# Attention and mixture-of-experts kernel: up weights and context laid out with the contracted dimension first, and the folds interleaved with the first group's work

### What is the reference?

```python
x = x + xattn(layernorm(x), ctx, itok, W_kvc, W_dq, W_uq, W_qr, W_uk, W_kr, W_uv, W_o)
x = x + moe(layernorm(x), w_gate, wi_0, wi_1, wo)          # 8 experts, top 2

# xattn: H, HD, R = 16, 128, 64; KVC, QC = 128, 192
kv_c = kv @ W_kvc;  q_c = q @ W_dq
q_nope = q_c @ W_uq;  q_rope = rope(q_c @ W_qr)            # 16 heads
k_nope = kv_c @ W_uk; v = kv_c @ W_uv;  k_rope = rope(kv_c @ W_kr)
scores = (q_nope . k_nope + q_rope . k_rope) * scale, masked by itok
out = softmax(scores) @ v;  return out @ W_o
```

### What was edited?

The host hands over W_uk, W_uv and W_uq transposed, the context of each group as 512 features x 256 tokens, and W_uq, W_qr and W_dq with their last 64 columns or rows doubled. The transposes of the weights and of the context, with VectorE's copies of the turned weights, are gone; the products of a fold are computed straight from the loaded tiles. High and low part of the context are taken from SBUF in one instruction each (1024 columns) in place of two from PSUM (512 columns). The context of the first group has its own tile. The setup and the prologue become one sequence (`PRO_NAMES`) over six PSUM banks (2 to 7), in which the folds of the heads stand between the steps of the first group; all 16 W_o slices have room at once, and the loads are issued in a new order. The order on ScalarE, VectorE and GpSimd follows; GpSimd issues its spare rows and list entries behind its first work. The diff, cut:

```diff
@@ -127,37 +127,37 @@
 
 
 
-BODY_NAMES = """pt00 pt01 pv00 pt02 pv01 x0 pt03 x1 pv02 qc pv03 c0 pt10 c1 qr00 pt11 kv pv10 pt12 qt00
+BODY_NAMES = """pt00 pt01 pv00 pt02 pv01 x0 pt03 x1 pv02 qc pv03 pt10 qr00 pt11 kv pv10 pt12 qt00
     qr01 pv11 pt13 pv12 qr10 qt01 pv13 kvc qr11 qt10 xt0 krt qt11 qa0 qa1 qa2 xt1 qa3 lg qa4 qa5 rk
     qa6 qa7""".split()
 OWN_KINDS = ("pt", "pv", "xt", "lg", "rk")
 
-PRO_NAMES = """x0 x1 qc c0 qr00 c1 qr01 qt00 kv qt01 qr10 kvc qr11 qt10 krt qt11 qa0 qa1 qa2 qa3 qa4 qa5
-    qa6 qa7""".split()
+PRO_NAMES = """x0 x1 kv qc kvc wa0 wa1 qr00 qr01 wa2 wa3 krt wa4 qt00 qr10 wa5 qt01 qr11 wa6 qt10 wa7 wa8
+    qt11 wa9 qa0 wa10 qa1 wa11 qa2 wa12 wa13 qa3 wa14 wa15 qa4 wb0 qa5 wb1 qa6 wb2 qa7 wb3 wb4 wb5 wb6 wb7
+    wb8 wb9 wb10 wb11 wb12 wb13 wb14 wb15""".split()
+PRO_SPLITS = """wkvc ctx wdq x0 x1 kv qc kvc wqr0 wqr1 wa0 wa1 wa2 wa3 krt wa4 qt00 wa5 qt01 wa6 qt10 wa7 wa8
+    qt11 wa9 qa0 wa10 qa1 wa11 qa2 wa12 wa13 qa3 wa14 wa15 qa4 wb0 qa5 wb1 qa6 wb2 qa7 wb3 wb4 wb5 wb6 wb7
+    wb8 wb9 wb10 wb11 wb12 wb13 wb14 wb15""".split()
 LAST_NAMES = [n for n in BODY_NAMES if n[:2] in OWN_KINDS]
 
 TURN_AT = {n[:2] + n[3]: i % 3 for i, n in enumerate(n for n in BODY_NAMES if n[:3] in ("pt0", "pv0"))}
 
 
-TURN_NAMES = [f"wt{h}" for h in range(H)]
-SETUP_NAMES = [f"{a}{h}" for h in range(H) for a in ("wa", "wb")]
-SPLIT_KINDS = ("x", "qc", "qt", "pt", "pv", "c", "kv", "kvc", "krt", "qa", "wa", "wb")
+SPLIT_KINDS = ("x", "qc", "qt", "pt", "pv", "ctx", "kv", "kvc", "krt", "qa", "wa", "wb")
 
 
 def split_names(names):
     return [n for n in names if n.rstrip("0123456789") in SPLIT_KINDS and n[:2] != "xt"]
 
 
-U_TURN = Units(TURN_NAMES, banks=(0, 1))
-U_SETUP = Units(SETUP_NAMES)
-U_PRO = Units(PRO_NAMES, U_SETUP)
+U_PRO = Units(PRO_NAMES, banks=(2, 3, 4, 5, 6, 7))
 U_BODY = Units(BODY_NAMES, U_PRO, G - 1)
 U_LAST = Units(LAST_NAMES, U_BODY)
-H_SMALL = 12
-WSPLITS = ["wdq", "wkvc", "wqr0", "wqr1"]
-H_SETUP = Splits(split_names(SETUP_NAMES[:2 * H_SMALL]) + WSPLITS + split_names(SETUP_NAMES[2 * H_SMALL:]))
-H_PRO = Splits(split_names(PRO_NAMES), H_SETUP)
-H_BODY = Splits(split_names(BODY_NAMES), H_PRO, G - 1)
+H_PRO = Splits(PRO_SPLITS)
+
+BODY_SPLITS = split_names(BODY_NAMES)
+BODY_SPLITS.insert(BODY_SPLITS.index("pt10"), "ctx")
+H_BODY = Splits(BODY_SPLITS, H_PRO, G - 1)
 H_LAST = Splits(split_names(LAST_NAMES), H_BODY)
 
 
...
@@ -272,13 +265,27 @@
         negmax = sb("negmax", [P, H], F32)
         rowsum = sb("rowsum", [P, H], F32)
         rinv = sb("rinv", [P, H], F32)
+        x2 = [sb(f"x2{s}", [P, D], F32) for s in range(GB)]
+        raw = ExitStack()
+        sb = maker(raw)
+        wdq_r = sb("wdq_r", [P, DC, 2 * P], F32)
+        wkvc_r = sb("wkvc_r", [P, DC, KVC], F32)
+        wqr0_r = sb("wqr0_r", [P, H * R], F32)
+        wqr1_r = sb("wqr1_r", [P, H * R], F32)
+        qs_i = sb("qs_i", [P, B], I32)
+        tri_r = sb("tri_r", [P, P], F32)
+        ctxT0 = sb("ctxT0", [P, DC, GT], F32)
+        zrow = sb("zrow", [P, D], F32)
+        raw.close()
+        sb = maker(attn)
         probs = sb("probs", [P, H, L], F32)
 
         tT_hi = [sb(f"tT_hi{i}", [P, HQ * L], F32R) for i in range(3)]
         tT_lo = [sb(f"tT_lo{i}", [P, HQ * L], F32R) for i in range(3)]
...
@@ -469,44 +483,41 @@
             def load_small():
                 sp.dma_start(tri_r[:, :], before).then_inc(w_small, 16)
                 sp.dma_start(qs_i[:, :], itok).then_inc(w_small, 16)
-                dq = W_dq.rearrange("(c p) n -> p c n", p=P)
-                sp.dma_start(wdq_r[:, :, 0:QC], dq).then_inc(w_small, 16)
-                sp.dma_start(wdq_r[:, :, QC:2 * P], dq[:, :, P:QC]).then_inc(w_small, 16)
-                sp.dma_start(wkvc_r[:, :, :], W_kvc.rearrange("(c p) n -> p c n", p=P)).then_inc(w_small, 16)
-                sp.dma_start(wqr0_r[:, :], W_qr[0:P, :]).then_inc(w_small, 16)
-                for half in range(2):
-                    sp.dma_start(wqr1_r[64 * half:64 * half + 64, :], W_qr[P:QC, :]).then_inc(w_small, 16)
                 sp.dma_start(wkr[:, :], W_kr).then_inc(w_small, 16)
                 sp.dma_start(wg[:, :, :], w_gate.rearrange("(c p) e -> p c e", p=P)).then_inc(w_small, 16)
 
+            def load_down():
+                sp.dma_start(wdq_r[:, :, :], W_dq.rearrange("(c p) n -> p c n", p=P)).then_inc(w_dq, 16)
+
+            def load_rope():
+                sp.dma_start(wqr0_r[:, :], W_qr[0:P, :]).then_inc(w_qr, 16)
+                sp.dma_start(wqr1_r[:, :], W_qr[P:2 * P, :]).then_inc(w_qr, 16)
+
             def load_up(i):
 
-                n = slice(i * HQ * HD, (i + 1) * HQ * HD)
-                sp.dma_start(uk_r[:, n], W_uk[:, n]).then_inc(w_fold[i], 16)
-                sp.dma_start(uq0_r[:, n], W_uq[0:P, n]).then_inc(w_fold[i], 16)
-                for half in range(2):
-                    sp.dma_start(uq1_r[64 * half:64 * half + 64, n], W_uq[P:QC, n]).then_inc(w_fold[i], 16)
-                sp.dma_start(uv_r[:, n], W_uv[:, n]).then_inc(w_fold[i], 16)
+                n = slice(i * HQ, (i + 1) * HQ)
+                sp.dma_start(ukT[:, n, :], W_uk.rearrange("(h p) n -> p h n", p=HD)[:, n, :]).then_inc(w_up[i], 16)
+                sp.dma_start(uqT[:, n, :], W_uq.rearrange("(h p) n -> p h n", p=HD)[:, n, :]).then_inc(w_up[i], 16)
 
             def load_out(i):
 
-                if i >= 3:
-
-                    wait_drained(sp, U_SETUP, f"wb{HQ * (i - 3) + HQ - 1}", 0)
-                sp.dma_start(wo_r[i % 3][:, :, :],
+                n = slice(i * HQ, (i + 1) * HQ)
+                sp.dma_start(uvT[:, n, :], W_uv.rearrange("(h p) n -> p h n", p=HD)[:, n, :]).then_inc(w_uv[i], 16)
+                sp.dma_start(wo_r[:, 4 * i:4 * i + 4, :],
                              W_o.rearrange("(h p) n -> p h n", p=HD)[:, 4 * i:4 * i + 4, :]).then_inc(w_o[i], 16)
 
             sp.dma_start(cst[:, :], consts).then_inc(w_cst, 16)
+            sp.dma_start(xin[:, :, :], x[0:GB].rearrange("b p d -> p b d")).then_inc(x_in, 16)
+            sp.dma_start(ctxT0[:, :, :], ctx[0].rearrange("(c p) t -> p c t", p=P)).then_inc(ctx0_in, 16)
+            sp.dma_start(wkvc_r[:, :, :], W_kvc.rearrange("(c p) n -> p c n", p=P)).then_inc(w_kvc, 16)
+            load_down()
+            load_small()
             load_up(0)
-            load_out(0)
-            load_up(1)
-            load_out(1)
-            load_up(2)
-            load_out(2)
-            load_up(3)
-            load_small()
-            load_out(3)
-            sp.dma_start(xin[:, :, :], x[0:GB].rearrange("b p d -> p b d")).then_inc(x_in, 16)
+            load_rope()
+            for i in range(1, NQ):
+                load_up(i)
+            for i in range(NQ):
+                load_out(i)
 
             def load_rows(k):
 
@@ -516,7 +527,7 @@
             def load_context(u, r, k):
 
                 wait_filled(sp, u, "x1", r)
-                sp.dma_start(xn[:, :, :], ctx[bass.ds(k * GB, GB)].rearrange("b p d -> p b d")).then_inc(c_in, 16)
+                sp.dma_start(ctxT, ctx[bass.ds(k, 1)].rearrange("o (c p) t -> p (o c) t", p=P)).then_inc(c_in, 16)
 
             def load_residual(g, s):
 
...
@@ -613,28 +620,21 @@
             def fill(u, name, ins):
                 ins.then_inc(filled[bank_of(u, name)], 1)
 
-            def fold_turn(h):
+            def fold_up(h):
 
                 if h % HQ == 0:
-                    pe.wait_ge(w_fold[h // HQ], 16 * N_FOLD)
-                o = wait_free(pe, U_TURN, f"wt{h}", 0)
-                cols = slice(h * HD, (h + 1) * HD)
-                for j, w in enumerate((uk_r, uq0_r, uq1_r, uv_r)):
-                    ins = pe.transpose(o[:, j * P:(j + 1) * P], w[:, cols], ident)
-                fill(U_TURN, f"wt{h}", ins)
-
-            def fold(h):
-
-                wait_drained(pe, U_TURN, f"wt{h}", 0)
-                t = wT[h % 2]
-                o = wait_free(pe, U_SETUP, f"wa{h}", 0)
-                pe.matmul(o[:, 0:P], t[:, 1, :], t[:, 0, :], start=True, stop=True)
-                fill(U_SETUP, f"wa{h}", pe.matmul(o[:, P:2 * P], t[:, 2, :], t[:, 0, :], start=True, stop=True))
+                    pe.wait_ge(w_up[h // HQ], 16 * N_UP)
+                o = wait_free(pe, U_PRO, f"wa{h}", 0)
+                pe.matmul(o[:, 0:P], uqT[:, h, 0:P], ukT[:, h, :], start=True, stop=True)
+                fill(U_PRO, f"wa{h}", pe.matmul(o[:, P:2 * P], uqT[:, h, P:2 * P], ukT[:, h, :], start=True, stop=True))
+
+            def fold_out(h):
+
                 if h % HQ == 0:
+                    pe.wait_ge(w_uv[h // HQ], 16)
                     pe.wait_ge(w_o[h // HQ], 16)
-                o = wait_free(pe, U_SETUP, f"wb{h}", 0)
-                fill(U_SETUP, f"wb{h}", pe.matmul(o[:, :], t[:, 3, :], wo_r[h // HQ % 3][:, h % 4, :],
-                                                  start=True, stop=True))
+                o = wait_free(pe, U_PRO, f"wb{h}", 0)
+                fill(U_PRO, f"wb{h}", pe.matmul(o[:, :], uvT[:, h, :], wo_r[:, h, :], start=True, stop=True))
 
```

(245 more changed lines are left out.)

69 lines of the change are left out of this document (30 added, 39 removed).

### What did one profiled run look like?

How to read it: one execution, slowest core, us unless ns; L and a number is a source line. 1 busy time by engine, 2 the same in 40 slices (tenths; PEclk the granted TensorE clock), 3 DMA queues, 4 the chain that set the end, 5 groups by cost and what they waited for, 6 DMA issues and landing times. The chain is left out here.

```text
span 1731.5 us, 33460 instructions
## 1 busy us (share of the span) xinstructions
PE 1608.9 (93%) x9912; PEld 1404.0 (81%) x9913; DVE 1181.5 (68%) x2496; ACT 754.0 (44%) x2033; POOL 490.0 (28%) x655
## 2 busy tenths in 40 slices
PE   6799999999999999999999999999984999999993
PEld 4698988989898898989889898988973777778873
DVE  6556777767677776767777676777765765556652
ACT  4243535435353543535354453535442544444441
POOL 1101121212112121211212121121202655566653
PEclk9879999999999999999999999999996999999997
DMA  9101010011101001110100110010305655556554
GB/s 276 37 25 37 25 36 30 30 42 42 36 24 36 30 30 42 42 36 24 36 30 30 42 42 35 26 36 18 103 25 173 174 98 99 95 100 112 101 99 71
DMA packets 59719, 105.34 MB, mean 61 GB/s; under 512 B 8880, under 2 KB 18352, under 8 KB 59696
## 3 DMA queue, kind: packets, MB, share of 16 engines
q0 software_dynamic: 18928, 39.66, 12.8%
q1 hardware_dynamic: 40768, 65.40, 11.2%
HBM read 68.53 MB, written 36.50 MB: 61 GB/s over the span
## 5 line engine op out<-in xcount | busy, mean ns | idle before, releaser
L1015 ACT ACTIVATE probs<-probs,negmax 128x128 f32<-128x128 f32 x512 | 198.7, 391 | 91.8 <-DVE negmax L1251 91.8
L999 ACT ACTIVATE tT_hi<-bank 128x512 fp32r<-128x512 f32 x256 | 150.7, 595 | 190.6 <-PE bank L764 148.0
L1757 POOL TENSOR_TENSOR rotc<-rotc,rots 128x256 f32<-128x256 f32 x64 | 47.4, 740 | 603.8 <-DVE rots L1290 603.8
L999 ACT ACTIVATE q_abs<-bank 128x512 fp32r<-128x512 f32 x192 | 114.7, 598 | 208.5 <-PE bank L695 121.6
L1208 DVE TENSOR_TENSOR tT_lo<-bank,tT_hi 128x512 fp32r<-128x512 f32 x256 | 174.6, 687 | 44.7 <-ACT tT_hi L999 44.0
L606 PE MATMUL bank<-Bo_hi,tT_hi 128*128 128x512 f32 x512 | 204.4, 399 | 0.2 <-DVE tT_lo L1208 0.2
L608 PE MATMUL bank<-Bo_hi,tT_lo 128*128 128x512 f32 x512 | 202.0, 395 | 0.0
L607 PE MATMUL bank<-Bo_lo,tT_hi 128*128 128x512 f32 x512 | 201.8, 394 | 0.0
L1208 DVE TENSOR_TENSOR q_abs<-bank,q_abs 128x512 fp32r<-128x512 f32 x192 | 129.6, 688 | 71.3 <-ACT q_abs L999 68.0
L1850 POOL DMA_INDIRECT rows_out<-ysb,ids x72 | 131.0, 1819 | 84.8 <-issue 55.7
L1690 DVE TENSOR_SCALAR ysb<-bank,listed 128x512 f32<-128x512 f32 x72 | 54.0, 751 | 140.5 <-DMA rows_out<-ysb,ids 139.5
(11 more groups left out here) (246 smaller groups left out, 4547.8 us busy)
## 6 DMA issues: line engine op xcount, KB each, us to landing
xin<-x SPq DMA_DIRECT2D x16, 512.0 KB, 4.1
x<-x SPq DMA_DIRECT2D x32, 256.0 KB, 2.7
xn<-ctx SPq DMA_DIRECT2D x16, 512.0 KB, 3.4
rows_out<-x SPq DMA_DIRECT2D x32, 256.0 KB, 2.0
xn_rows<-xn SPq DMA_DIRECT2D x32, 256.0 KB, 2.0
wi<-L_ffn_wi SPq DMA_DIRECT2D x16, 512.0 KB
wo_r<-L_xattn_W_o SPq DMA_DIRECT2D x4, 1024.0 KB, 10.1
wos<-L_ffn_wo SPq DMA_DIRECT2D x8, 512.0 KB, 5.9
```

The costliest lines, as they stand in the source:

```text
L999: act.activation(dst, o[:, n0:n1], ACT.Copy).then_inc(hi_done, 1)
L1015: ins = act.activation(probs[:, h, :], probs[:, h, :], ACT.Exp, bias=negmax[:, h:h + 1], accum_out=rowsum[:, h:h + 1])
L1757: pool.tensor_tensor(c_[:, :, 0:h], c_[:, :, 0:h], s_[:, :, h:R], ALU.subtract).then_inc(rot_done, 1)
```

### How fast was the old version?

| what | value |
|---|---|
| median of 3 runs | 1733.12 us (1721.61 to 1734.57) |
| the profiled execution's own time | 1733.29 us |
| span of its trace | 1731.5 us |
| mean granted TensorE clock | 0.969 |
| TensorE busy, share of the span | 1608.9 us, 93% |
| VectorE, ScalarE, GpSimd busy | 1181.5, 754.0, 490.0 us |
| TensorE clock granted, 0 to 40 us; 40 to 60; 60 to 80; 80 to 100; 100 to 120 | 1.00; 0.74; 0.89; 0.76; 0.67 |
| moved by DMA, 0 to 20 us and 20 to 40 us | 292 and 302 GB/s |
| moved by the hardware DMA queue in the first 80 us | 12.70 MB |

### What happened to the run time?

Run time went down by 2.6%.

| | before | with the change |
|---|---|---|
| median, four runs each | 1732.31 us (1721.61 to 1734.57) | 1686.26 us (1684.95 to 1690.58) |
| ratio, 95% interval | | 0.9743 (0.971 to 0.9776) |
| the profiled execution, its span | 1733.29, 1731.5 us | 1690.58, 1688.8 us |
| mean granted TensorE clock in it | 0.969 | 0.977 |

The change takes about 46 us, 2.6%. In a second session the whole change took 1690.09 us (1688.28 to 1694.83, six runs) beside 1728.94 (eleven runs): a ratio of 0.9784 (0.9752 to 0.9816).

The account below looks back on a forecast made before the run. TensorE was taken to limit the loop, with loads a second bound ahead of it. An earlier loop start (29 us) plus dropped loop transposes (13) made 42 us off 1733: predicted 1691 us, range 1675 to 1712.

Parts of the forecast that it names:

- The loop's transposes: In the 15 loop rounds: dropping eight context transposes saves TensorE some 0.45 us a block, 0.9 a round, 13 us in all.
- The context's landing, and the reads of 1024 columns from SBUF: In the loop: context lands rounds before needed; one SBUF read replaces two from PSUM, costing nothing TensorE waits for.
- The start of the loop: Ahead of the loop: it begins at about 62 us, not 91.3, 29 earlier; the range holds starts from 52 to 75.
- The first wait: At the kernel's beginning: TensorE's wait stays near 9.5 us, as rows, context and down weights replace the first weights.
- The work: TensorE's work ahead of the loop: 37.0 and 28.3 us, less some 10 for weight and 1 for context transposes, about 54.
- The standing: Ahead of the loop: folds fill the 10 us TensorE stood from 52.7 to 91.3; the group's work runs during fold waits.
- The second bound: Loads ahead of the loop: 12.7 MB at about 300 GB/s end at 42 us, later if slowed, four output folds remaining.
- The clock: TensorE's low clock, 0.88 from 91.3 to 175 us: a loss of 10 us that may go or grow, only in the range.
- The way to slower: Steady early work brings the 0.67 clock over some 250 us of the loop, costing over 80, ending at 1770; slower 0.03.

### Why the sum came out, and which of its terms did not

**The main cause.** The change took 46 us (1732.31 to 1686.26). In the traces, 42.7 us apart, half of that, 21.4 us, is the loop starting at 69.9 and not at 91.3 us; 13.0 us is the work of the context's transposes in the loop, shown by putting them back; and 9.5 us is TensorE's clock in the first round of the loop, which was granted at 0.87 before and 1.00 after. The rest of the kernel is about 1 us longer.

**The loop's transposes: right.** The prediction priced a block of four transposes at 0.45 us by the distance of its neighbours in the timeline, 0.9 us a round, 13 us in all, and said that TensorE had no time to spare for them. With the context turned on TensorE again and all else kept, the stretch up to the first logits, which holds one round's transposes, took 68.3 us and not 67.5, and the stretch from the first logits to the last, which holds those of 14 rounds, 1130.6 and not 1118.4: 13.0 us over 15 rounds, 0.87 a round. The context's landing, and the reads of 1024 columns from SBUF, cost TensorE nothing that shows. The page "TensorE: Matmul & The Clock Gate" of the Trainium skill, section "Part 4: PE-mode transpose", puts a 128x128 transpose of bf16 data at some 275 ns in a kernel. The trace agrees on the duration for float32, 272 ns, but the engine is free for the next one long before: eight a round at that duration would be 33 us over the loop, and 13.0 were measured.

**The start of the loop: right way, 29 us said, 21.4 measured.** This term was mis-sized in three places, and a fourth was rounding.

- The first wait. The prediction kept it at 9.5 us, since other loads take the place of the first weights; it is 14.3. It counted the landing and not what lies between landing and TensorE's first instruction. Before, TensorE began with weights as they had landed. Now it begins with normalised rows, and VectorE's program has the low parts of W_kvc (the weights of the latents) and of the context ahead of the normalisation. So the rows, which had landed by 4.95 us in the run that shows it, follow the load of W_kvc: ScalarE began to split these weights into high and low part at 8.29 us, and TensorE began 6.0 us later. With the rows' statistics taken ahead of the low part of W_kvc, that distance was 3.9 us, in both traces. So 2.1 us of the wait are the place of the statistics. The normalisation was not moved ahead of the two low parts, so what that would save is open.
- The work. The prediction put it at 54 us; between 14.3 and 69.9 us TensorE is busy 47.5. It had taken off some 10 us for the weights' transposes; without them, and nothing else changed, TensorE was busy 6.3 us less in the folds. What else made the work shorter was not taken apart; the granted clock, 0.94 and not 0.92 and 0.87, goes the same way.
- The standing. The prediction allowed for none in between; TensorE stands 8.1 us there, 3.6 of it for the split of the rotary weights, 2.6 for GpSimd's rotation and 1.9 for the last eviction.

Up by 4.8 and 8.1 and down by 6.5 makes 6.4 of the miss, and the rest is that 9.5 and 54 were rounded down to 62. The second bound that it gave, loads that end at 42 us, was met, and held nothing up at the end: DMA moved 340 GB/s from 22.7 to 41 us and 23 GB/s from 41 to 54.

With the rotary weights split earlier the 3.6 us went, but 3.3 us of other standing came in their place. The loop still started 2.4 us earlier behind the same first wait, with 2.2 us less work in the stretch at a clock of 1.00. In two more executions with the same prologue the loop started at 71.6 and 71.7 us, so in these the term is some 19.6 us and not 21.4.

**Where those 21.4 us come from: the interleaving, mostly.** With the weights laid out and nothing else changed, the loop started only 2.8 us earlier and the kernel took 1729.52 us beside 1731.57, a ratio of 0.9992 (0.9962 to 1.0022). TensorE worked 6.3 us less in the folds and waited 4.8 us more for the slices of W_o (8.5 us and not 3.7). In the old order the loads of W_o paced the folds. The other 18.6 us need the rest of the change, in which the first group's work, which needs few bytes, goes first, and the folds whose weights come last go last, and no wait of TensorE ends directly on a load. That the interleaving carries them is what is left when the layout alone gives 2.8; which share belongs to the order, to the six PSUM banks, to the first group's laid-out context and to a higher clock ahead of the loop was not taken apart. The clock has a part in it: with unread matmuls added to the old kernel where TensorE stood, the first group's stretch ran at 1.00 and not 0.87, and took 35.7 us and not 38.6 although work was added.

**The clock: left to the range, and it was 9.5 us.** The prediction had seen the loss (0.88 from 91.3 to 175 us) but put it into the range, "may go or grow", and its sum held nothing for it. It went, and that happened to pay for the start that fell short: 21.4 + 13.0 + 9.5 = 44 against 29 + 13 = 42. So the total was met by two misses that cancel, which is luck. With 40 unread matmuls in the old kernel, placed where TensorE stood, the first round fell from 77.8 to 68.3 us in the execution traced, and the kernel from 1731.57 to 1723.05 us, ratio 0.9956 (0.9932 to 0.9981): steadier work ahead of the loop brought the full clock by itself. The times of single executions fit: of 34 of the kernel before, 27 took 1726 to 1736 us and seven 1718 to 1722; no traces of these seven were kept, but the mean clocks on record for six of them are 0.975 to 0.979, and those of the slower ones 0.966 to 0.975. Against 1720 the whole change gains 30 to 34 us, about the earlier start and the transposes.

**What stays open.** Steady work is not the whole rule. With the rotary weights split earlier, TensorE was busy for all of 41 to 54 us and for 11.6 of the next 13.5, and the clock still fell to the half level (0.53) for the 16 us behind; so did it in a second trace (0.52), and the executions spread over 14 us (1680.4 to 1693.7, and 1684.5 to 1698.8), against 5.6 and 6.6 of the whole change. The last thing ahead of the loop was the same in both kernels, 26 matmuls of the output folds in 11.3 us and then 1.9 us of standing in the whole change and 2.0 with the earlier split; behind it the clock stayed at 1.00 in the one and fell in the other. The page "TensorE: Matmul & The Clock Gate" of the Trainium skill, section "What's actually happening", says that the throttled state is the default and that activity releases it. The run with added matmuls agrees with it; the two traces with the earlier split do not follow from it alone, for the clock fell behind activity. What sets the fall off was not found. The whole change may meet it too: of its ten executions one, at 1694.83 us, has a mean clock of 0.975 and lies 3 us and more above the others.

**The way to slower** was the low clock holding on for 250 us with steadier work. In no trace with the change is the clock low behind the first round: it is 1.00 from there up to the last logits.

### What carries over to other kernels?

Turning data on the engine that limits a loop costs the distance between starts, not the duration of a transpose, and laying the data out on the host gave that back in full. In a setup that was paced by loads, taking work away gave next to nothing: begin with the work that needs few bytes and put the work on the last bytes last. When something that was loaded early is prepared by an engine that works in order, look at what stands ahead of it in that engine's program, for one late load there holds it too. Before a step is called faster by a few microseconds at the start of a kernel, look at the granted clock in the stretch behind it, for it can give back or take more than the step.

### What did the runs show of the hardware?

- Adding 40 matmuls to the waits ahead of a loop made the kernel 8.5 us faster; the clock in the first round behind them was 1.00 over 68.3 us in the execution traced, and 0.87 over 77.8 us before.
- The clock can fall to about the half level behind 13 us in which TensorE was fully busy and 12 to 14 us in which it stood only some 2 us (0.53 from 67.5 to 83.3 us, 0.52 from 65.8 to 81.7 us).
- In these traces TensorE's first instructions run slowly where the profile's granted clock still reads 1.00. The timeline of the kernel after, start and duration:

```profile
16.28 0.42 PE L614 MATMUL bank<-q_abs,wkvc_hi 128*128 128x256 f32 x1
16.50 0.41 PE L615 MATMUL bank<-q_abs,wkvc_lo 128*128 128x256 f32 x1
...
17.94 0.28 PE L613 MATMUL bank<-q_abs,wkvc_hi 128*128 128x256 f32 x1
18.06 0.28 PE L614 MATMUL bank<-q_abs,wkvc_hi 128*128 128x256 f32 x1
```

The same matmuls start 0.22 us apart and then 0.12 us apart, close to the ratio of the two clock levels (1.2 and 2.4 GHz). Later in the kernel the record and the distance agree: matmuls of 256 columns start 0.21 us apart in the stretch whose clock reads 0.53 (rotary weights split earlier), and 0.12 apart at the start of the loop of the whole change, where it reads 1.00. So in the first microseconds the distance between starts shows the level more surely than the record of the clock does.
